# Attention scores in three fp32r products, the values' products one slot later, and four of the second layer's weight low halves made later

### What does this kernel compute?

```python
x = x + tanh(g_xattn[0]) * L0_xattn(layernorm(x), ctx, mask_a)
x = x + tanh(g_ffn[0])   * L0_ffn(layernorm(x))
x = x + tanh(g_xattn[1]) * L1_xattn(ctx, layernorm(x), mask_b)   # pass C
x = x + tanh(g_ffn[1])   * L1_ffn(layernorm(x))

def L1_xattn(x, latents, mask):           # 8 heads of 64, per batch 256 latents
    x, latents = layer_norm(x), layer_norm(latents)
    q = latents @ Wq
    k, v = split(concat([x, latents]) @ Wkv)          # 320 keys
    q, k = l2norm(q) * q_scale, l2norm(k) * k_scale   # per head
    sim = q @ k.T * 8                                 # fp32
    attn = softmax(where(mask, sim, -max))
    return layer_norm((attn @ v) @ Wo)
```

### What was edited?

The query and key copies out of PSUM go to fp32r tiles (`qc_hi`, `kc_hi`) on ACT; DVE makes the remainders (`qc_lo`, `kc_lo`) from the same PSUM banks, in four operations of 128x512 and two of 128x256 before slot 0 and four of 128x512 beside slots 1 and 2; the scores are three fp32r products instead of one fp32 product, the first of which waits only for the high halves. `c_values(m)` and ACT's copy of its result stand in slot m+1; the output projection of batch 0 stands beside slot 5 instead of 4. Four of the fourteen `w1` low halves that Pool made during the slots are made after the last rows are ready, ahead of `ffn(L1)`'s own Pool work. Score banks are shuffled. The hunks left out rename semaphores, cut `q32` and `k32` to two tiles each and shift counts.

```diff
@@ -128,7 +128,7 @@
 W0_PIECES, WA_PIECES, W1_PIECES = by_units(L0, W0_UNITS), pieces(WA_COLS, WA_COLS // 2), by_units(L1, W1_UNITS)
-W0_EARLY, W0_NEXT, W1_IN_L0, W1_IN_START = 11, 4, 5, 5
+W0_EARLY, W0_NEXT, W1_IN_L0, W1_IN_START, W1_LATE = 11, 4, 5, 5, 4
 
@@ -287,12 +287,13 @@
         kv_hi, kv_lo = (sb(n, [P, TOK], F32R, scope=scope_c) for n in ("kv_hi", "kv_lo"))
-        q32, k32, v32 = (sb(n, [P, TILES, INNER], scope=scope_c) for n in ("q32", "k32", "v32"))
+        q32, k32 = (sb(n, [P, 2, INNER], scope=scope_c) for n in ("q32", "k32"))
+        v32 = sb("v32", [P, TILES, INNER], scope=scope_c)
+        qc_hi, qc_lo = (sb(n, [P, 4, NT], F32R, scope=scope_c) for n in ("qc_hi", "qc_lo"))
         sq = sb("sq", [P, 2, INNER], scope=scope_c)
         ss = sb("ss", [P, 2 * TILES + 1, H1], scope=scope_c)
         rqb = sb("rqb", [P, 3, (2 * TILES + 1) * H1], scope=scope_c)
-        qcT = sb("qcT", [P, NB, 4, NT], scope=scope_c)
-        kcT = sb("kcT", [P, NB, 4, KEYS], scope=scope_c)
+        kc_hi, kc_lo = (sb(n, [P, NB, 4, KEYS], F32R, scope=scope_c) for n in ("kc_hi", "kc_lo"))
         sc = sb("sc", [P, 3, 4, KEYS], scope=scope_c)
...
@@ -394,7 +395,7 @@
                        2: ([], [("p", "v", 2), ("p", "v", 3)], [("tk", 1, 0), ("tk", 1, 2)]),
-                       4: ([], [("o", 0, 0)], [])}
+                       5: ([], [("o", 0, 0)], [])}
 
@@ -454,7 +455,7 @@
 
-        SCORE_BANKS = {(m, t): {(0, 1): (2, 7), (1, 0): (4, 3), (4, 1): (5, 6), (5, 1): (5, 6)}.get((m, t), (0, 1)) for m in range(SLOTS) for t in range(2)}
+        SCORE_BANKS = {(m, t): {(0, 0): (2, 7), (1, 0): (4, 3), (4, 1): (5, 6), (5, 1): (5, 6)}.get((m, t), (0, 1)) for m in range(SLOTS) for t in range(2)}
 
@@ -592,7 +593,7 @@
                     w1_lo_part(u - L0.units + W1_IN_L0)
-            rest = list(range(W1_IN_L0 + W1_IN_START, L1.units))
+            rest = list(range(W1_IN_L0 + W1_IN_START, L1.units - W1_LATE))
 
@@ -620,6 +621,9 @@
             inverse_root(rs[:, 1, 2:4], mv[:, 2:4, 1], 2, 14).then_inc(r_made, 1)
+            pool.wait_ge(S_OF[L1.name].rows, 2)
+            for u in range(L1.units - W1_LATE, L1.units):
+                w1_lo_part(u)
             for u in range(L1.units - 1):
...
@@ -905,21 +909,27 @@
                 b, g = divmod(m, 4)
-                pe.wait_ge(c_tq, TQ.index(("tq", b, g // 2 * 2)) + 1)
-                pe.wait_ge(c_tk, TK.index(("tk", b, g // 2 * 2)) + 1)
+                queries, keys = TQ.index(("tq", b, g // 2 * 2)) + 1, TK.index(("tk", b, g // 2 * 2)) + 1
+                pe.wait_ge(c_th, TURNS.index(("tk", b, g // 2 * 2)) + 1)
                 if m < AHEAD:
                     if (m, t) == (1, 0):
                         pe.wait_ge(c_lat, 1)
                     if (m, t) == (1, 1):
-                        pe.wait_ge(c_sm, 2)
+                        pe.wait_ge(c_sm, 4)
                 elif (m, t) == (4, 1):
                     pe.wait_ge(c_tk, len(TK))
                 else:
                     pe.wait_ge(c_sm, {(5, 0): 18, (5, 1): 20, (6, 0): 22}.get((m, t), 4 * m + 2 * t))
-                for half in range(2):
-                    part = slice(64 * half, 64 * half + 64)
-                    pe.matmul(bank[SCORE_BANKS[m, t][half]][:, 0:KEYS], qcT[part, b, g, t * P:(t + 1) * P], kcT[part, b, g, :],
-                              start=True, stop=True).then_inc(c_s, 1)
+                for n, (q, k) in enumerate(((qc_hi, kc_hi), (qc_lo, kc_hi), (qc_hi, kc_lo))):
+                    if n == 1:
+                        pe.wait_ge(c_tq, queries)
+                        pe.wait_ge(c_tk, keys)
+                    for half in range(2):
+                        part = slice(64 * half, 64 * half + 64)
+                        mm = pe.matmul(bank[SCORE_BANKS[m, t][half]][:, 0:KEYS], q[part, g, t * P:(t + 1) * P],
+                                       k[part, b, g, :], start=(n == 0), stop=(n == 2))
+                        if n == 2:
+                            mm.then_inc(c_s, 1)
 
@@ -998,9 +1008,6 @@
                         c_turn_p(m, kt)
-                    if m == SLOTS - 2:
-                        c_turn_p(m + 1, 0)
-                        c_turn_p(m + 1, 1)
                     for w in second:
@@ -1008,13 +1015,11 @@
                         c_scores(m + AHEAD, 1)
-                    if m == SLOTS - 1:
-                        pe.wait_ge(c_o, SLOTS - 2)
-                        pe.wait_ge(c_yd, 1)
-                        c_out(1, (0, 1))
-                    c_values(m)
-                    if m == SLOTS - 1:
-                        c_out(1, (2,))
+                    if m > 0:
+                        c_values(m - 1)
+                    if m == SLOTS - 2:
+                        c_turn_p(m + 1, 0)
+                        c_turn_p(m + 1, 1)
                     for w in third:
@@ -1022,6 +1027,12 @@
                         c_scores(5, 1)
+                pe.wait_ge(c_o, SLOTS - 2)
+                pe.wait_ge(c_yd, 1)
+                c_out(1, (0, 1))
+                c_values(SLOTS - 1)
+                pe.wait_ge(c_o, SLOTS - 1)
+                c_out(1, (2,))
                 pe.wait_ge(S_OF[L1.name].rows, 1)
...
@@ -1213,16 +1224,18 @@
                 if w[0] == "tq":
-                    act.copy(qcT[:, b, c:c + 2, :].rearrange("p a b -> p (a b)"), from_[:, :]).then_inc(c_tq, 1)
+                    if b == 1:
+                        act.wait_ge(c_s, 16)
+                    act.copy(qc_hi[:, c:c + 2, :].rearrange("p a b -> p (a b)"), from_[:, :]).then_inc(c_th, 1)
                 elif w[0] == "tc":
                     for k in range(NB):
-                        ins_ = act.activation(kcT[:, k, :, NT:KEYS],
+                        ins_ = act.activation(kc_hi[:, k, :, NT:KEYS],
                                               from_[:, :].rearrange("p (c j) -> p c j", c=4)[:, :, k * NCTX:(k + 1) * NCTX],
                                               ACT.Copy, scale=qks[:, 0:1])
-                    ins_.then_inc(c_tk, 1)
+                    ins_.then_inc(c_th, 1)
                 else:
-                    act.activation(kcT[:, b, c:c + 2, 0:NT], from_[:, :].rearrange("p (c j) -> p c j", c=2), ACT.Copy,
-                                   scale=qks[:, 0:1]).then_inc(c_tk, 1)
+                    act.activation(kc_hi[:, b, c:c + 2, 0:NT], from_[:, :].rearrange("p (c j) -> p c j", c=2), ACT.Copy,
+                                   scale=qks[:, 0:1]).then_inc(c_th, 1)
 
...
@@ -1306,12 +1319,14 @@
                         c_norms(1)
-                    c_o_in(m)
+                    if m > 0:
+                        c_o_in(m - 1)
                     for w in third:
                         c_work(w)
                     if m == 3:
                         c_exps(5, 0)
                         c_exps(5, 1)
+                c_o_in(SLOTS - 1)
 
@@ -1611,10 +1626,34 @@
             def c_work(w):
+                if w[0] in ("tq", "tk"):
+                    turned_low(w)
                 if w[0] == "p" and w[1] != "v":
                     n = QK_TILES.index(w)
                     dve.wait_ge(c_sq, n + 1)
                     c_sum(sum_at(w[1], w[2]), sq[:, n % 2, :])
+
+            def turned_low(w):
+
+                _, b, c = w
+                dve.wait_ge(c_th, TURNS.index(w) + 1)
+                if w[0] == "tq":
+                    dve.tensor_tensor(qc_lo[:, c:c + 2, :].rearrange("p a b -> p (a b)"), bank_of(w)[:, :],
+                                      qc_hi[:, c:c + 2, :].rearrange("p a b -> p (a b)").bitcast(F32), ALU.subtract)\
+                       .then_inc(c_tq, 1)
+                    return
+                if w[0] == "tc":
+                    for k in range(NB):
+                        to = (slice(None), k, slice(None), slice(NT, KEYS))
+                        turned = bank_of(w)[:, :].rearrange("p (c j) -> p c j", c=4)[:, :, k * NCTX:(k + 1) * NCTX]
+                        ins_ = dve.scalar_tensor_tensor(out=kc_lo[to], in0=turned, scalar=qks[:, 0:1],
+                                                        in1=kc_hi[to].bitcast(F32), op0=ALU.mult, op1=ALU.subtract)
+                    ins_.then_inc(c_tk, 1)
+                    return
+                to = (slice(None), b, slice(c, c + 2), slice(0, NT))
+                dve.scalar_tensor_tensor(out=kc_lo[to], in0=bank_of(w)[:, :].rearrange("p (c j) -> p c j", c=2),
+                                         scalar=qks[:, 0:1], in1=kc_hi[to].bitcast(F32), op0=ALU.mult,
+                                         op1=ALU.subtract).then_inc(c_tk, 1)
 
...
@@ -1706,15 +1745,20 @@
                     row_stats((2 * b, 2 * b + 1), given=True)
-                rows_in(slice(0, 2), 1, 0, c_roots).then_inc(c_xn, 1)
-                r = root_made(2, 2, 2, c_roots)
+                rows_in(slice(0, 2), 2, 0, c_roots).then_inc(c_xn, 1)
+                r = root_made(2, 2, 4, c_roots)
                 dve.scalar_tensor_tensor(out=nmr[:, 2:4], in0=mv[:, 2:4, 0], scalar=-1.0, in1=r,
```

(34 more changed lines are left out.)

### What did one profiled run look like?

The page is one execution under the profiler, slowest core; times in us unless marked ns, Lnnn a source line. Parts: engine busy times, 40 slices in busy tenths (PEclk is TensorE's granted clock), DMA queues, the critical chain, the costliest instruction groups (busy, mean ns, idle before and its releaser), DMA issues.

```text
span 207.5 us, 3090 instructions; the slowest of 8 cores (206.4 to 207.5 us)
## 1 busy us (share of the span) xinstructions
PE 178.2 (86%) x955; PEld 129.8 (63%) x955; DVE 132.1 (64%) x347; ACT 130.0 (63%) x291; POOL 127.7 (62%) x144
## 2 busy tenths in 40 slices
PE   1379798889999796999979889799869999999983
PEld 1256676568887465654665465557747788888861
DVE  3459538676566958377873667575588556666562
ACT  3069638999766568698995878841366454454451
POOL 0569974699589746069864499952024955656640
PEclk9995899999999997899999999999999999999999
DMA  5999999500000000000000000000000000000001
GB/s 117 278 272 327 321 322 331 229 0 0 5 0 0 0 3 2 0 2 0 0 3 0 0 0 3 0 2 3 0 0 0 2 3 0 0 0 0 3 0 52
DMA packets 4994, 11.82 MB, mean 57 GB/s; under 512 B 497, under 2 KB 2290, under 8 KB 4850
## 3 DMA queue, kind: packets, MB, share of 16 engines
q1 hardware_dynamic: 4258, 10.07, 15.2%
q0 software_dynamic: 144, 1.18, 1.7%
q10 hardware_dynamic: 576, 0.38, 1.1%
HBM read 11.36 MB, written 0.26 MB: 56 GB/s over the span
## 4 chain that ended last, share of the span: by engine, by line
PE 46%; ACT 16%; DVE 14%; POOL 12%; issue 6%; DMA 2%; POOLq 1%; ACTq 0%; DVEq 0%
PE bank L761 16%; PE bank L773 10%; ACT sc L1234 6%; POOL w_lo L507 4%; DVE sc L1655 4%; POOL h_lo L530 4%; PE bank L954 3%; PE bank L632 3%; DMA first<-in_first 2%; PE bank L745 2%; PE bank L870 2%; ACT sq L1196 2%; PE bank L837 2%; DVE small L1659 2%; PE bank L893 2%
## 5 line engine op out<-in xcount | busy, mean ns | idle before, releaser
L530 POOL TENSOR_TENSOR h_lo<-h,h_hi 128x512 fp32r<-128x512 f32 x38 | 48.7, 1294 | 32.1 <-ACT h_hi L1131 32.0
L507 POOL TENSOR_TENSOR w_lo<-w_raw,w_hi 128x384 fp32r<-128x384 f32 (+1 forms) x40 | 40.5, 1035 | 10.1 <-DVE g L1509 2.9
L1121 ACT ACTIVATE act_t<-bank 128x512 f32<-128x512 f32 (+2 forms) x42 | 23.9, 578 | 25.3 <-PE bank L761 25.3
L1523 DVE TENSOR_TENSOR h<-act_t,bank 128x512 f32<-128x512 f32 x36 | 24.6, 686 | 22.6 <-ACT act_t L1121 22.4
L538 POOL TENSOR_TENSOR sc<-sc,small 128x320 f32<-128x320 f32 x32 | 22.5, 724 | 16.0 <-DVE small L1666 15.6
L1131 ACT CAST h_hi<-h 128x512 fp32r<-128x512 f32 (+2 forms) x42 | 24.7, 595 | 4.3 <-DVE h L1520 2.0
L761 PE MATMUL bank<-xs_hi,w_hi 128*128 128x512 f32 (+1 forms) x68 | 26.9, 396 | 0.0
L761 PE MATMUL bank<-xs_lo,w_hi 128*128 128x512 f32 (+1 forms) x68 | 26.7, 393 | 0.0
L761 PE MATMUL bank<-xs_hi,w_lo 128*128 128x512 f32 (+1 forms) x68 | 26.7, 393 | 0.0
L1534 DVE TENSOR_TENSOR h<-h,bank 128x512 f32<-128x512 f32 x36 | 24.2, 685 | 2.9
L1234 ACT ACTIVATE sc<-sc,small,rqb 128x320 f32<-128x320 f32 x32 | 20.7, 648 | 6.2 <-DVE small L1659 6.1
(11 more groups left out here) (220 smaller groups left out, 345.4 us busy)
## 6 DMA issues: line engine op xcount, KB each, us to landing
w_raw<-in_w SPq DMA_DIRECT2D x7, 576.0 KB, 19.1
w_raw<-in_w SPq DMA_DIRECT2D x8, 384.0 KB, 8.0
sel<-in_sel POOLq DMA_DIRECT2D x1, 1152.0 KB, 12.3
wa_raw<-in_wa SPq DMA_DIRECT2D x2, 384.0 KB, 10.4
w_raw<-in_w SPq DMA_DIRECT2D x1, 573.0 KB, 23.6
x_res<-in_x SPq DMA_DIRECT2D x2, 128.0 KB, 5.3
wA<-in_wA SPq DMA_DIRECT2D x1, 256.0 KB, 3.0
wo<-in_wo SPq DMA_DIRECT2D x1, 256.0 KB, 10.1
```

What stands on the lines that cost most here:

```text
L507: return pool.tensor_tensor(lo[:, at:at + width], raw[:, at:at + width], hi[:, at:at + width].bitcast(F32), ALU.subtract)
L530: pool.tensor_tensor(h_lo[0:w, u % HS_BUFS, :], h32[0:w, u % H_BUFS, :], h_hi[0:w, u % HS_BUFS, :].bitcast(F32), ALU.subtract).then_inc(S. ...
L1121: act.activation(act_t[0:w, u % 2, part], a_bank(u)[0:w, part], ACT.Silu).then_inc(S.silu, 1)
L1523: ins_ = dve.tensor_tensor(h, a, b, ALU.mult)
```

### How long did it take before?

| what | value |
|---|---|
| median time, 3 runs | 209.06 us (209.0 to 209.37) |
| time of the profiled execution | 209.44 us |
| span of its slowest core | 207.5 us |
| busy over the span | PE 178.2 us, DVE 132.1, ACT 130.0, Pool 127.7 |
| pass C's slots, first masked score to last values' product | 86.6 to 139.8 us |
| score matmuls (L921) | 64 records, 11.9 us busy, 468 ns mean, for 16 pairs of 128x320 tiles |
| Pool's normalising multiplies (L538) | 32, 22.5 us |
| low halves of weights on Pool (L507), whole span | 40, 40.5 us, 1035 ns mean |
| idle time of ACT before `ocT` (waits for the values' product) | 4.4 us in 4 waits, longest 1.9 |

### What was expected?

Pass C was taken as paced by a chain through DVE's masking, ACT's exponentials and Pool's multiplies, not PE. Terms +1.5 +1.5 -0.4 -1.2 -0.6 gave +0.8 us, less a little for unseen slack: 209.7 us, between 207.7 and 211.0.

### Did it help?

Slower: a run takes 3.2% more time than it did.

The changed kernel takes 215.62 us (215.38 to 216.39, 4 runs) against 209.08 us: ratio 1.0316, 95% interval 1.0291 to 1.034, so 6.5 us slower where 0.6 us was forecast. In the profiled execution the slowest core's span went from 207.5 to 214.3 us.

What follows compares the result with a forecast made beforehand.

Steps and rivals of the forecast that it cites:

- Extra work before slot 0: Before slot 0, some 3.6 us of new DVE operations against 3.17 us idle: first mask about 1.5 us later.
- its allowance for waits: Before slot 0, one operation delays the scaled keys and others wait for ACT's copies; included in the 1.5 us, not sized separately.
- Extra work between the batches: Two DVE operations ahead of key scaling, two ahead of the next mask: keys 1.3 us, slot 4's first mask 1.5 us later.
- Faster scores: Three fp32r products take some 0.43 us against 0.74 us; DVE waits at few places, so about 0.4 us gained.
- Values a slot later: At slot 3, neither ACT's 0.63 us wait before its copy nor PE's order holds it up: about 1.2 us back.
- the tail's products are the same: After the last normalising, the tail's products stay as before; no time was added for them.
- Four low halves behind the last rows: Moved low halves fall into the second feed-forward's routing, where Pool waits: cost nothing.
- 0.6 us back in the slots: In slots 4 to 6, one low half fewer frees DVE's small operation: 0.3 us twice, 0.6 us gained.
- The strongest way to the other side: Low halves sink into DVE's idle time, values' shift unties ACT and PE: 1.5 us earlier, 207.6 us; chance of faster 0.33.

### Why was the prediction wrong?

The forecast was 209.7 us, 0.6 us slower; it is 215.62, 6.5 us slower, outside the range of 207.7 to 211.0.

The main cause is the scores' part (three products, and low halves of queries and keys): with it alone the kernel took 212.88 us against 209.29, 3.6 us of the 6.5. Inside it, it is the ten operations on VectorE (DVE) that make the low halves of queries and keys, by the place that they have in DVE's order ahead of each batch's first masks. Without these ten the same kernel took 209.16 us; with them, but with high halves in place of their results and all but two of the scores' waits for them taken out, 212.82. Then come the four late low halves of `w1`, 210.73 us alone (+1.4), and the values' products a slot later, 210.27 alone (+1.0). That is 6.0 of the 6.5 us; the rest stays open.

Point by point:

- Extra work before slot 0, +1.5 us forecast. Direction and place were right, the size was not: +2.44 us on a core at full clock. This is the term that was mis-sized at the main cause. It rested on 3.17 us of idle time on DVE, read from the slowest core. On that core the granted clock was 0.79 from 78 to 86 us, which had delayed the scores and stretched the idle time; a core at full clock had 1.70 us. The new operations there take 3.3 us from start to start, and DVE waits 0.9 us more for ACT's copy ahead of the first: 3.3 + 0.9 - 1.7 = 2.5. With 1.70 in place of 3.17 the forecast's own sum would have given about 3.0, so its allowance for waits was too large, and part of the misreading was hidden by that.
- Extra work between the batches, +1.5 us forecast: +1.3 us measured, near, in part by luck. Beyond the first batch's delay the key scaling began 1.9 us later, not 1.3, since DVE also waited for ACT's copy there (0.96 us), but then it took 1.80 us where it had taken 2.61; no run isolates why.
- Faster scores, -0.4 us forecast: 0.2 us. The three products are as fast as said, a pair of tiles in 0.45 us instead of 0.74, but with them alone, without the low halves' operations, the first mask came only 0.17 us earlier: little of what the masks wait for is the products themselves.
- Values a slot later, -1.2 us forecast and "the tail's products are the same": this step failed in sign. With it alone the pace up to slot 7's first mask gained 1.33 us, as said, but then the output projection of batch 0, moved to slot 5, stood ahead of slot 7's last scores (1.61 us), and the values' products of the last slots queued behind ACT's exponentials and copies (0.79 us). Net +1.07 us at the routing. The 1.61 and the 0.79 us are put down to these by the waits in the timeline, not by a run of each.
- Four low halves behind the last rows, "nothing", and 0.6 us back in the slots: both failed. The forecast asked whether Pool had time there, which it had, and not whom it would block. A comparison of the routing with two SBUF inputs took 1.27 us instead of 0.42 and ended 0.27 us after Pool did. The slots gave back 0.22 us by the first half of slot 7 and 0.08 by the second.
- The clock was left out. The longer routing left TensorE idle for 2.81 us instead of 1.82, and on most cores the granted clock fell to 0.5 behind it. With matmuls put into that gap in the changed kernel the clock stayed at 1.00 and the time was 214.91 us, against 215.62, so this costs 0.7 us of the 6.5 (1.0 by the ratios to the kernel before). It is no fourth part: with the late low halves alone the clock fell too, and with each of the two others alone the gap stayed at 1.82 us.

The strongest way to the other side that was named, low halves sinking into idle time, had the right question in it. Between the batches the idle time was there as read (3.1 us); ahead of the first batch a core at full clock had half of what was read, 1.70 us.

### What carries over to other kernels?

Read slack from a core whose clock was full in that stage, and compare it on several cores; here the slowest core of the kernel before was the one whose clock had dipped there, and 1.5 us of its idle time were the dip's. An operation put ahead of the critical one in an engine's fixed order costs its full length beyond the idle time there, whether or not anybody waits for its result: 3.3 us of them moved the first mask by 2.46 us with all of the scores' waits and by 2.44 us with two of them. Before work is moved into an engine's idle stretch, look at what runs beside it there (Pool's four operations made one of DVE's take 1.27 us instead of 0.42), and at how long TensorE then stands still (2.81 us instead of 1.82).

### What was not expected of the hardware?

- The clock answers to a small change of a gap: with 1.82 us idle ahead of the gates' transposes it stayed at 1.00 behind them on all eight cores, with 2.8 us it fell on seven of eight in the kernel with the late low halves alone and on six of eight in the changed one. The cost differs: 131.2 us from first projection to end without the fall, 131.8 to 133.1 with it.
- DVE's operation was not slowed in proportion beside Pool's; it ended just after one of them had ended. The comparison started at 153.07, about 1 us before the last of Pool's four ended (154.07), and ended 0.27 us after that, where it takes 0.42 us alone. DVE's small operation of the slots, 0.16 us alone, shows the same at other lengths on the slowest core of the changed kernel:

```profile
122.63 0.28 DVE L1698 SCALAR_TENSOR_TENSOR small<-small,rqb 128x2 f32<-128x2 f32 x1
130.07 0.59 DVE L1698 SCALAR_TENSOR_TENSOR small<-small,rqb 128x2 f32<-128x2 f32 x1
...
121.50 1.40 POOL L539 TENSOR_TENSOR sc<-sc,small 128x320 f32<-128x320 f32 x2 [0.72 <-DVE small L1705]
127.71 2.94 POOL L539 TENSOR_TENSOR sc<-sc,small 128x320 f32<-128x320 f32 x4 [0.17 <-DVE small L1705]
```

It ended at 122.91 and 130.66, Pool's at 122.90 and 130.65.
